# Two attention blocks on one core: how the relative-position terms are split, which queue carries which transfers, and where the maxima stand

### What does this kernel compute?

```python
def block(x, w_qkv, b_qkv, w_out, b_out, rel_pos_h, rel_pos_w):      # twice, each with its own weights
    q, k, v = heads(gn(x) @ w_qkv + b_qkv)                           # 96 heads of [1024, 16]
    attn = einsum('bqc,bkc->bqk', q * 16 ** -0.5, k)                 # [96, 1024, 1024]
    rel_h = einsum('bhwc,hkc->bhwk', q, table(rel_pos_h))            # [96, 32, 32, 32]
    rel_w = einsum('bhwc,wkc->bhwk', q, table(rel_pos_w))
    attn = softmax(attn + rel_h[..., :, None] + rel_w[..., None, :])
    return x + (attn @ v) @ w_out + b_out
```

### What does the change do?

The relative banks are copied whole by ScalarE into `rel_b`, which frees the bank; GpSimd then writes the rounded `rel_a` and the rest into `rel_b`, both over 128 x 1024. The column terms' matmuls write the bank in the order of the tokens, and each relative bank is filled in two steps of 24 matmuls. SyncE's queue keeps the places of the maxima's operands (now at units 28, 29, 30 and 0), the maxima rows and the row terms; ScalarE's queue issues the saves, the other places and the stores of the output. The maxima stand in units 1 to 30 (before: 4 to 31), placed by an account of the times of TensorE and VectorE; the projections and relative terms stand earlier in a group, the normalisation one unit later, and the copy of the values' sums is cut in two. The value matmuls keep their places.

```diff
-N_QK = 6
+N_QK, N_W, N_H = 6, 2, 2
...
+def fixed_work(at):
+    pe = [PE_STEP if k < 2 else PE_VALUES * len(VALUES_AT.get(u % HPG, ())) for u in range(UNITS) for k in range(3)]
+    dve = [DVE_AT.get((u, k), 0) for u in range(UNITS) for k in range(3)]
+    for n in range(3 * UNITS):
+        for kind, arg in at[n // 3][n % 3]:
+            pe[n] += PE_TIME[kind]
+            dve[n] += DVE_TIME.get((kind, arg), DVE_TIME.get(kind, 0))
+    return pe, dve
+def place_pieces(at):
+    rest = max_pieces()
+    pe, dve = fixed_work(at)
+    first, last = 3 * MAX_UNIT, 3 * LAST_MAX + 3
+    own_pe, own_dve = (sum(time[kind] for kind, _ in rest) for time in (PE_TIME, DVE_TIME))
+    rate = (sum(dve[first:last]) + own_dve) / (sum(pe[first:last]) + own_pe)
+    out = [[[] for _ in unit] for unit in at]
+    out[0] = [list(step) for step in at[0]]
+    t = work = 0.0
+    held, closing = 99, 0
+    for n in range(first, last):
+        t, work = t + pe[n], work + dve[n]
+        for piece in at[n // 3][n % 3]:
+            out[n // 3][n % 3].append(piece)
+            if piece[0] == "rel":
+                held = 2
+            if piece[0] == "relq":
+                closing = 2
+        coming = pe[n + 1] if n + 1 < last else 0
+        room = 2 + (n % 3 == 2)
+        while rest and held and (rest[0][0] == "turn" or n == last - 1 or room and work + 0.35 < rate * (t + coming)):
+            kind, arg = rest.pop(0)
+            room -= kind == "max"
+            held -= 1
+            out[n // 3][n % 3].append((kind, arg))
+            t, work = t + PE_TIME[kind], work + DVE_TIME[kind]
+        closing -= 1
+        if closing == 0:
+            held = 99
+    assert not rest
+    out[UNITS - 1] = [list(step) for step in at[UNITS - 1]]
+    return out
 def round_pieces(s):
     at = [[[], [], []] for _ in range(UNITS)]
-    places = {**V_AT, **QK_AT, **{(10 + 2 * n, 2): ("norm", n) for n in range(2)}}
+    places = {**V_AT, **QK_AT, **{(11 + 2 * n, 2): ("norm", n) for n in range(2)}}
     if s % GPI == 0:
-        places.update({(14 + n, 0): ("proj", n) for n in range(3)})
+        places.update({(16 + n, 1): ("proj", n) for n in range(3)})
     if s % GPI == 1:
-        places.update({(2 + 2 * n, 2): ("xt", n) for n in range(4)})
-        places.update({(10, 1): ("gn", 0), (13, 1): ("gn", 1)})
-    places[0, 1] = ("turn", HPG - 1)
+        places.update({(2, 0): ("xt", 0), (3, 2): ("xt", 1), (5, 0): ("xt", 2), (6, 2): ("xt", 3)})
+        places.update({(9, 1): ("gn", 0), (11, 1): ("gn", 1)})
+    places[UNITS - 1, 2] = ("turn", HPG - 1)
     for (u, step), piece in places.items():
         at[u][step].append(piece)
-    rest = max_pieces()
-    steps = [(u, k, (1 if k < 2 else 1.3 * (u % HPG in (1, 2))) + sum(SHARE[kind] for kind, _ in at[u][k]))
-             for u in range(MAX_UNIT, UNITS) for k in range(3)]
-    total, left = len(rest), sum(weight for _, _, weight in steps)
-    every = total / left
-    due = 0
-    for u, k, weight in steps:
-        due += weight * every
-        while rest and total - len(rest) < due - 0.2:
-            at[u][k].append(rest.pop(0))
-    at[UNITS - 1][2] += rest
-    return at
-MAX_UNIT = 4
-SUMS_AT, REC_AT = (4, 0), (8, 0)
+    return place_pieces(at)
+MAX_UNIT, LAST_MAX = 1, 30
+M_AT = (28, 29, 30)
+SUMS_AT, REC_AT = (5, 0), (9, 0)
+VALUES_AT = {1: (0,), 2: (1,)}
+COPY_AT = {2: 0, 3: 1}
+PE_STEP, PE_VALUES = 0.24, 1.25
+PE_TIME = {"max": 0.24, "turn": 0.12, "rel": 1.0, "relq": 1.0, "qk": 0.95, "q2": 0, "v": 0.95, "vt": 0.8, "norm": 0.25, "proj": 1.9, "xt": 0.6, "gn": 0.4}
+DVE_TIME = {"max": 0.7, "turn": 0.28, ("qk", 1): 1.4, "q2": 1.9, "vt": 0.85, "norm": 0.7, "proj": 0.7, "xt": 1.4, ("gn", 0): 0.8, ("gn", 1): 1.2}
+DVE_AT = {**{(u, 0): 0.7 for u in COPY_AT}, (7, 0): 0.8}
 V_AT = {(1, 2): ("v", 0), (3, 1): ("vt", 0)}
-QK_AT = {(17, 0): ("qk", 0), (18, 0): ("qk", 1), (21, 2): ("q2", 0),
-         (24, 0): ("rel", 0), (26, 0): ("rel", 1), (28, 0): ("rel", 2), (30, 0): ("rel", 3)}
-SHARE = {"qk": 0, "v": 1, "q2": 0, "vt": 0, "rel": -1, "turn": 0, "norm": 0, "proj": 0, "xt": -1, "gn": -1}
+REL_AT = (20, 22, 24, 26)
+QK_AT = {(14, 0): ("qk", 0), (15, 0): ("qk", 1), (16, 2): ("q2", 0)}
+for _n, _u in enumerate(REL_AT):
+    QK_AT.update({(_u, 0): ("rel", _n), (_u, 1): ("relq", _n)})
+UNNUMBERED = ("q2", "relq")
 BODY = [round_pieces(s) for s in range(GPR)]
...
-            def place_m(j, half):
...
+            def place_m(j):
+                sp.dma_start(qm[0:HD, j, :].bitcast(F32), qk_a[j:GC:HPG, :]).then_inc(m_placed[j], 16)
+                sp.dma_start(km[0:HD, j, :].bitcast(F32), qk_a[GC + j:P:HPG, :]).then_inc(m_placed[j], 16)
+                sp.dma_start(qm[M_W:M_W + W, j, :].bitcast(F32), rel_a[0][j:P:HPG, :]).then_inc(m_placed[j], 16)
+                sp.dma_start(qm[M_H:M_H + H, j, :].bitcast(F32), rel_a[1][j:P:HPG, :]).then_inc(m_placed[j], 16)
+            def next_h(p, c, j):
+                sp.dma_start(qs[p][HROW:HROW + 2 * KH, j, :].bitcast(F32),
+                             d_h[p, c + 1, :, :, j].rearrange("a h t -> (a h) t")).then_inc(h_placed[j], 16)
...
-                    place_max(HPG - 1, s % 2, BODY_NO[s, ("turn", HPG - 1)], i)
-                    place_m(0, 0)
-                    sp.wait_ge(qkb_ready, group + 2)
-                    place_m(0, 1)
+                    place_m(HPG - 1)
                     for u in range(UNITS):
                         c, j = u // HPG, u % HPG
-                        if u < 22 and u not in (13, 17, 21):
+                        if c < CHUNKS - 1:
                             sp.wait_ge(scores_ready, i * (GPR * UNITS * 2) + 2 * (s * UNITS + u) + 2)
-                        if u < 2 * (HPG - 1):
-                            place_m(1 + u // 2, u % 2)
-                        if u in (6, 7, 8):
-                            save_qk(u - 6)
-                        if u in (9, 10):
-                            save_w(u - 9)
-                        if u == 11:
-                            save_h(p, 0)
-                        if u == 12:
-                            save_h(p, 1)
-                        if u == 13:
-                            sp.wait_ge(qk_saved, 16 * N_QK * (group + 2))
-                        if u in (13, 15):
-                            place_k(p, u - 13)
-                        if u in (14, 16):
-                            place_q(p, u - 14)
-                        if u == 17:
-                            sp.wait_ge(w_saved, 16 * 2 * (group + 2))
-                        if u in (17, 18, 19, 20):
-                            place_w(p, u - 17)
-                        if u == 21:
-                            place_h(p, group + 1)
-                        if u == 22 and s % GPI == 2:
+                            next_h(s % 2, c, j)
...
-                        for turned in range(HPG - 1):
+                        for turned in range(HPG):
                             if u == PLACE_AT[s][turned]:
                                 place_max(turned, p, BODY_NO[s, ("turn", turned)], i)
+                        if u == M_AT[0]:
+                            sp.wait_ge(rel_a_ready, 2 * (group + 3))
+                        if u in M_AT:
+                            place_m(M_AT.index(u))
...
+            def two_parts(n, done, no, i):
+                read(pool, no, i)
+                if follows(done):
+                    pool.wait_ge(h_saved if n else w_saved, 16 * (N_H if n else N_W) * done)
+                    for j in range(HPG):
+                        pool.wait_ge(m_placed[j], 16 * N_M * done)
+                nc.gpsimd.tensor_tensor(rel_a[n][:].bitcast(F32R), rel_b[n][:], zero[:].to_broadcast([P, T]), ALU.subtract).then_inc(rel_a_ready, 1)
+                pool.wait_ge(rel_a_ready, 2 * done + n + 1)
+                nc.gpsimd.tensor_tensor(rel_b[n][:].bitcast(F32R), rel_b[n][:], rel_a[n][:], ALU.subtract).then_inc(rel_b_ready, 1)
...
-            def rel_heads(n, done, no, i):
+            def rel_copy(n, done, no, i):
                 written(act, no, i)
                 if follows(done):
-                    act.wait_ge(w_saved if n < 2 else h_saved, 16 * 2 * done)
-                    for j in range(HPG):
-                        act.wait_ge(m_placed[j], 16 * N_M * done)
-                dst, src = rel_views(rel_a, n, bank[no % BANKS], F32R)
-                nc.scalar.activation(dst, src, ACT.Copy).then_inc(rel_a_ready, 1)
+                    act.wait_ge(h_saved if n >= 2 else w_saved, 16 * (N_H if n >= 2 else N_W) * done)
+                half, src = n % 2, bank[no % BANKS][:]
+                if n < 2:
+                    dst = rel_b[0][:].rearrange("p (h b w) -> p h b w", b=2, w=16)[:, :, half, :]
+                    src = src.rearrange("p (h w) -> p h w", w=16)
+                else:
+                    dst = rel_b[1][:, HALF * half:HALF * half + HALF]
+                nc.scalar.activation(dst, src, ACT.Copy).then_inc(free[no % BANKS], 1)
...
+            def bulk(u, s, group, p, i):
```

(157 more changed lines are left out.)

75 lines of the change are left out of this document (32 added, 43 removed).

### What does the profiler show before the change?

The page is one execution under the profiler, slowest core; times in us unless marked ns, Lnnn a source line. Parts: engine busy times, 40 slices in busy tenths (PEclk is TensorE's granted clock), DMA queues, the critical chain, the costliest instruction groups (busy, mean ns, idle before and its releaser), DMA issues.

```text
span 4116.4 us, 77932 instructions
## 1 busy us (share of the span) xinstructions
PE 3734.8 (91%) x24531; PEld 1961.5 (48%) x24531; DVE 2720.2 (66%) x4762; ACT 1977.5 (48%) x3423; POOL 404.4 (10%) x195
## 2 busy tenths in 40 slices
PE   3999899989999999999999999999999999999998
PEld 1444445445444454545445454444545444444544
DVE  4766676666667676766667667666676666667665
ACT  0245454554545445544545554445454554545444
POOL 3010011000100010011000100010011001100100
PEclk7799999999999999998989999999898999999998
DMA  4444554355445543544355445444554355345543
GB/s 121 100 115 105 144 126 114 95 135 138 104 110 132 123 121 101 144 122 116 99 131 140 102 116 133 122 114 108 142 129 110 97 148 134 94 121 136 126 103 99
DMA packets 201346, 491.04 MB, mean 119 GB/s; under 512 B 60828, under 2 KB 101812, under 8 KB 191092
## 3 DMA queue, kind: packets, MB, share of 16 engines
q1 hardware_dynamic: 159984, 438.91, 41.7%
q10 hardware_dynamic: 40908, 46.49, 5.1%
HBM read 202.86 MB, written 193.97 MB: 96 GB/s over the span
## 4 chain that ended last, share of the span: by engine, by line
PE 58%; DVE 18%; DMA 11%; issue 6%; ACT 4%; ACTq 2%; SPq 1%; DVEq 0%; POOL 0%; POOLq 0%
PE ps_u L960 14%; PE ps_m L924 13%; DVE mx L701 11%; PE ps_s L950 10%; PE ps_m L916 10%; DMA rsum<-rec_b 4%; PE ps_m L882 4%; DMA qs<-d_h 4%; PE ps_m L979 2%; DVE rel_b L696 2%; ACT rel_a L541 2%; PE ps_m L891 2%; DMA sums<-att 2%; ACT probs L588 1%; PE ps_m L965 1%
## 5 line engine op out<-in xcount | busy, mean ns | idle before, releaser
L588 ACT ACTIVATE probs<-ps_s 128x512 f32<-128x512 f32 x3072 | 1730.8, 597 | 1547.4 <-PE ps_s L950 1023.9
L701 DVE TENSOR_REDUCE mx<-ps_m 128x1 f32<-128x512 f32 x3136 | 1983.6, 681 | 316.6 <-PE ps_m L924 309.0
L924 PE MATMUL ps_m<-km,qm 80*128 80x512 f32 x3136 | 1476.8, 483 | 118.0 <-DVE rel_b L696 57.5
L950 PE MATMUL ps_s<-qs,ks 128*128 128x512 f32 x3072 | 1296.3, 440 | 76.4 <-ACT probs L588 41.7
L924 PEld LDWEIGHTS ps_m<-km,qm 80*128 80x128 f32 x3136 | 621.7, 201 | 995.9 <-DVE mx L701 365.0
L960 PE MATMUL ps_u<-probs,vv 128*32 128x512 f32 x6176 | 901.2, 658 | 26.7 <-DVE att L797 26.2
L950 PEld LDWEIGHTS ps_s<-qs,ks 128*128 128x128 f32 x3072 | 606.0, 202 | 279.4 <-ACT probs L588 120.2
L696 DVE TENSOR_TENSOR rel_b<-ps_m,rel_a 128x512 fp32r<-128x512 f32 x200 | 179.5, 899 | 469.1 <-ACT rel_a L541 469.1
L916 PE MATMUL ps_m<-qx,tab 128*128 128x32 bf16 x9600 | 429.0, 206 | 26.8 <-POOL qx L498 26.6
L916 PEld LDWEIGHTS ps_m<-qx,tab 128*128 128x128 bf16 x9600 | 404.1, 107 | 94.2 <-issue 60.6
L496 POOL TENSOR_TENSOR rel_b<-qk,qx 64x1024 f32<-64x1024 f32 x50 | 121.1, 2423 | 2541.4 <-DVE qx L676 2507.8
(11 more groups left out here) (84 smaller groups left out, 1074.0 us busy)
## 6 DMA issues: line engine op xcount, KB each, us to landing
qm<-rel_a SPq DMA_DIRECT2D x392, 128.0 KB, 4.1
qs<-d_w SPq DMA_DIRECT2D x196, 256.0 KB
qs<-d_h ACTq DMA_DIRECT2D x1344, 32.0 KB
ks<-d_k SPq DMA_DIRECT2D x98, 384.0 KB
qs<-d_q SPq DMA_DIRECT2D x98, 384.0 KB
d_q<-qk_a SPq DMA_DIRECT2D x98, 256.0 KB, 4.4
d_k<-qk_a SPq DMA_DIRECT2D x98, 256.0 KB, 5.1
d_w<-rel_a SPq DMA_DIRECT2D x49, 512.0 KB, 5.1
```

The source lines that it names most:

```text
L588: nc.scalar.activation(probs[:, unit % RING, HALF * step:HALF * step + HALF], ps_s[n % BANKS][:], ACT.Exp).then_inc(exp_done, 1)
L701: nc.vector.tensor_reduce(mx[:, j, n // 2, n % 2:n % 2 + 1], bank[no % BANKS][:], AX.X, ALU.max).then_inc(free[no % BANKS], 1)
L924: nc.tensor.matmul(dst[:], qm[0:M_ROWS, j, P * (n // 2):P * (n // 2) + P], km[0:M_ROWS, j, HALF * (n % 2):HALF * (n % 2) + HALF], start=Tr ...
L950: nc.tensor.matmul(ps_s[n % BANKS][:], ks[p][:, j, P * c:P * c + P], qs[p][:, j, cols], start=True, stop=True).then_inc(scores_ready, 1)
```

### What were the times without the change?

| what | value |
|---|---|
| times of three runs | 4111.37, 4131.34, 4150.26 us |
| profiled execution: time, span | 4118.12 us, 4116.4 us |
| 130 to 4100 us of the span: TensorE busy, VectorE busy, ScalarE busy, GpSimd busy | 3671.67, 2649.14, 1965.89, 365.69 us |
| the same stretch: granted TensorE clock, DMA share, rate | 0.92, 0.48, 120 GB/s |
| chain that ended last, by engine | PE 58%, DVE 18%, DMA 11%, issue 6%, ACT 4% |
| `d_w<-rel_a`: issued by, size, us to landing | SyncE, 512.0 KB, 5.1 |
| VectorE idle before the copy of the value sums (L714), 49 copies | 248.3 us |
| `qs<-d_h`: issued by, count, size | ScalarE, 1344 transfers, 32.0 KB |

### Faster or slower?

The kernel now needs 1.1% more time.

The changed kernel takes 4173.57 us (median of seven runs, 4169.1 to 4180.94), the one before 4131.34 us. The ratio is 1.0109, with a 95% interval of [1.008, 1.0139]: 1.1% slower, where 3900 us was forecast.

The account below looks back on a forecast made before the run. TensorE and VectorE, meeting at three shared banks, were taken to set the pace, about 82.7 us a group. Savings of 2, 3.5 and 0.5 us less 1 us, over 48 groups, plus 10 us setup gave 3901 us; range 3750 to 4060 us.

Parts of the forecast that it names:

- VectorE's waits for the relative terms are on the path and their tails are worth 2 us a group: At the shared banks: taking tails and 9.8 us of waiting off VectorE ends TensorE's waits for tails, 2 us a group.
- Half of the waits for maxima go: At the shared banks: freeing them sooner and spreading maxima over 30 units removes about half these waits, 3.5 us a group.
- Two halves of a relative bank save 0.5 us a group: In the relative stretches: cutting both in halves saves a little more in short stalls, 0.5 us a group.
- The added risk is the reciprocals behind the saves: On ScalarE's queue: the reciprocals' transfer, already waited for, shares it with 512 KB saves; 1 us a group added.
- GpSimd off the path: On GpSimd: four more operations, 9.5 us a group beside 7.6 us busy, put none of that on the path.
- The setup is 10 us longer: Before the loop: setup gains some 10 us of GpSimd work, added once to the total.
- The sum: Whole kernel: 48 groups at -5.0 us each plus 10 us of setup, -230 us, or 3901 us.
- second term: In the sum: about half of TensorE's waits for maxima vanish, 3.5 us a group.
- first term: In the sum: TensorE's waits for the relative tails vanish, 2 us a group.
- The strongest slower way: Reciprocals queue behind up to two saves, about 6 us a group more; banks gain only 3 us; 4285 us, no separate chance.

### Why was the prediction wrong?

**Main cause.** The change is two changes of opposite sign. Its new split of the relative terms (ScalarE copies a bank, GpSimd makes both parts) makes the kernel 5% faster: alone, in the kernel before, it gave 3924.86 us (ratio 0.9505). That this is close to the 3900 us forecast for the whole is chance, as the forecast took only 2 us a group for it. The rest of the change costs 6% on top (3924.86 to 4173.57 us, 5.2 us a group). Of that, 2.5% is the account by which the maxima are placed, a rule that gives VectorE work in proportion to TensorE's time: with the even rule of before in its place and nothing else undone, the kernel took 4083.0 us (0.9855). Another 2.2% is the traffic on the queues where a group ends and begins: with the queues as before and three of the four heads' operands placed later, and the account kept, it took 4081.84 us (0.9894). With both undone, and one head's operands placed three units earlier than in that run, it took 3986.07 us (0.9651).

**VectorE's waits for the relative terms are on the path and their tails are worth 2 us a group: right that they cost, mis-sized, and not over the whole group.** With the split alone the group shortened by 4.3 us ((4129.84 - 3924.86) / 48), all of it in the relative block, the eight units that hold the relative matmuls, from 26.1 to 20.9 us. Of these 5.2 us, 1.2 us were visible idle time of TensorE, which went to nothing. The larger part is the clock, which the prediction left out: in this block TensorE was granted the lower of its two levels, 1.2 GHz, for 9.9 us a group before and for 0.04 us with the split. The 48 matmuls of a column term took 2.8 to 2.9 us at both levels, but half of a chunk's value matmuls took 1.87 us at the lower and 0.99 us at the higher; at that pace for all but relative matmuls and idle time the lower level cost an estimated 3.7 us a group. Why the clock stays up with the split is not shown.

**Half of the waits for maxima go, because they are spread over 30 units instead of 28: this step failed.** The account does not spread them. It gives VectorE work in proportion to TensorE's time and so puts 25 to 31 of a group's 64 maxima into the eight units that also hold the relative matmuls, where 15 or 16 stood before. Three shared banks carry no stock from one step to the next: VectorE starves while relative matmuls run (for 1.74, 1.20 and 2.22 us in one block) and is then asked for three maxima at once. The block took 28.3 us for an estimated 23.0 us of TensorE work, and 19.5 us for 18.7 us when the maxima were spread evenly. The waits for maxima did fall (365.0 to 229.5 us), and the scores' waits for exponentials rose instead (120.2 to 440.7 us), because units without maxima let the scores run ahead of ScalarE; with the even rule these were 111.8 us.

**Two halves of a relative bank save 0.5 us a group: not borne out.** A bank that is open over two steps leaves two for everything else. What the halves cost with the maxima out of their way was not measured alone. With even maxima the block runs without a visible gap, so it is small there.

**The added risk is the reciprocals behind the saves, 1 us a group: wrong queue and wrong transfer.** The waits for them fell, from 81.8 to 23.1 us at the weight loads and from 49.2 to 21.5 us at the matmuls. With the queues put back alone they were 43.3 and 75.8 us, so they did not grow by sharing ScalarE's queue with the saves; that run's units 4 to 7 were also 0.9 us shorter, which leaves less time for them, and the two were not separated. Their issue did take 2.12 us instead of 0.91 us on average. With the queues put back it took 1.17 us and the kernel 4173.82 us, but this does not show that the issue costs nothing, as other waits grew in that run. What costs is what the prediction did not look at, SyncE at the end of a group. It issues 16 places of about 0.6 us within four units, ahead of the row terms, after a load of 768 KB in every third group. Before, the same 16 issues stood in the first units of a group, but the row terms were on ScalarE's queue, and the first maxima, which need the places, stood at unit 4 and not at unit 1. In the changed kernel the first maxima and the scores of unit 4 wait for them. Units 0 to 3 took 11.3 us instead of 8.0 us; the maxima moved there account for 1.6 us of that by the estimate, and 1.6 us are added stall. With queues and places undone they took 9.1 us. With the queues put back alone they took 9.2 us, but units 8 to 15 then took 3.1 us more, with longer waits for the reciprocals and for the row terms; only with the places later as well did these go back (23.6 to 19.7 us).

**GpSimd off the path: right for the four operations added, not for all of GpSimd.** It did 832.0 us of work instead of 404.4 us, in operations of 1.89 and 2.38 us, in the changed kernel and in the fast one with the split alone alike (831.5 us). But in the changed kernel, with the relative terms earlier, their first matmuls wait for an older operation of GpSimd, the last part of their operand `qx`: 23.0 us in all between 250 and 4000 us of the span, 0.5 us a group, where the kernel before shows no such wait. GpSimd's share of the chain rose from 0% to 4%.

**The setup is 10 us longer: right in sign, and about half of it.** The loop's first scores matmul starts at 161.8 us instead of 156.2 us, 5.6 us later.

**The sum** thus missed by 273 us through its second term, half of the waits for maxima, and through a cost that was not in it, the places on SyncE's queue. Its first term was too small, which alone would have made the kernel faster than forecast. The strongest slower way named beside it (4285 us) rested on the reciprocals behind the saves on ScalarE's queue; the loss was on SyncE's queue and in the places of the maxima.

**Open.** The last 1.5%, between 3986.07 and 3924.86 us, was not taken apart. The halves, the earlier relative block, the reciprocals one unit later and the maxima from unit 1 on are in it together. Most of it lies in units 16 to 18, where the kernel at 3986.07 us takes about 4 us a group more than its work and the one with the split alone about 1 us, and in unit 31 (1.5 and 0.4 us). With the places later and the queues not put back the kernel took 4588.57 us, 11% slower, as the row terms then stand behind the places on SyncE. Why the queues put back alone lengthen the waits in units 8 to 15 is not shown. Nor is it shown why the clock holds in the relative block with the split.

### What carries over to other kernels?

Where engines meet at a few buffers, a rate that is right over a group is not enough: work must be spread so that no step asks an engine for more than the buffers hold, and work for the consumer belongs away from steps in which the producer is long with something else. Count the pieces in each stretch of a new schedule before trusting its average. When a queue is given only the transfers that are waited for soon, look at what else is left on it, at the issue time of each (here 0.6 us, 16 in four units) and at what stands ahead at the boundary of an iteration. A change of several parts is forecast part by part, since one can be worth 5% and the others lose 6%. An edit that leaves the total as it was can still have moved the loss: compare the stretches of a group before calling it without effect.

### What did the runs show of the hardware that was not expected?

- The issue of a transfer is not of a fixed length. The same second reciprocal transfer took ScalarE a mean of 0.91 us to issue before, 2.12 us with the saves on the same queue, 1.17 us with the queues put back alone, and 0.73 us with queues and places undone; the places of one head took SyncE 2.4 us to issue in a quiet stretch and 5.6 us in a crowded one.
- The column terms can be written into the bank in the order of the tokens, at a stride of 16 elements, at no visible cost: 48 relative matmuls take about 2.8 us before and with the split alone (2.88 and 2.91 us in the two traces), and ScalarE's copy falls to 597 ns on average, where its copy in `rel_a` took 833 ns.
- The pace of the column terms' matmuls hardly depends on the clock: 48 of them take 2.8 to 2.9 us at a granted 1.00 and at 0.50, where eight value matmuls take 0.99 and 1.87 us.
- The granted clock rose from 0.914 to 0.957 in the kernel that got slower. TensorE's busy time was the same to 0.1% (3734.8 and 3737.8 us), so neither of the two says which kernel is faster.
